# A two-layer mixer on eight cores: bias off the early fold, products walked another way, x2 as ninth expert, maxima split by tokens, smaller masks, new orders

### What is the reference?

```python
xn = layernorm(x)                                   # x: 2 x 1024 x 128
s  = linear_attention(xn)                           # elu + 1 kernel, 16 heads of 8
# feed-forward of layer 0, for each token by itself
h = rmsnorm(xn, gamma1)
q = (h @ Wq + bq)                                   # 16 heads x 8
k, v = split((h @ Wdown + bdown) @ Wup + bup)       # 16 heads x 8 each
att = softmax(einsum('bthd,btgd->bthg', q, k) / sqrt(8))
out = einsum('bthg,btgd->bthd', att, v)
x2 = xn + (out @ Wo + bo)
h2 = rmsnorm(x2, gamma2)
gate = softmax(h2 @ Wg + bg)                        # 8 experts
y = x2 + einsum('btd,edf,bte->btf', h2, We, gate)
x = x + s * silu(y)
# layer 1: causal softmax attention with ALiBi and LoRA weights, times silu of a
# feed-forward (ternary weights, hidden 512, gelu, two layer norms)
xn = layernorm(x)
x = x + causal_attention(xn) * silu(ffn(xn))
```

### What does the change do?

- The folding of the weights waits for three loads and no longer for the broadcast of the bias `b_qkv` to 128 partitions; the bias is prepared in `token_bias`, later. VectorE normalises the first two tiles instead of ScalarE.
- `products_av` multiplies the same elements with d innermost (8 long, written at a stride of 16) instead of g (16 long, contiguous).
- The weighted experts take the whole gate factor (`wg`), `x2` becomes a ninth slice of `em`, and one reduction over nine replaces a reduction over eight and `add_x2`. The mean of squares takes its epsilon from a column beside `x2`, and its factor from the gains, so `mean_square` is gone.
- The maxima are split into parts while tokens are on the partitions (128x8), then all three parts are turned at once in bf16, and ScalarE copies the rows out.
- The mask product of a causal unit covers 260 columns in two matmuls instead of 386 in one.
- `normalise_hidden` moves from VectorE to GpSimd.
- The lists of calls of all engines are laid anew (one excerpt of four is shown).

```diff
-AT = [sum(WIDTH[:k]) for k in range(TP)]
+AT = [WIDTH[-1] + sum(WIDTH[:k]) for k in range(TP - 1)] + [0]
+MIXED = WIDTH[-1]
...
-        EARLY, LATE, L1W, OPS = 4, 2, 3, 4 + TP
+        EARLY, LATE, L1W, OPS = 3, 2, 3, 4 + TP
...
+            def normalise(t):                                   # VectorE
+                v.wait_ge(root, 1)
+                nc.vector.tensor_scalar(xs[:, t, :], x_sb[:, t, :], mv[:, t, 0:1], rstd[:, t:t + 1],
+                                        ALU.subtract, ALU.mult).then_inc(xs_first, 1)
...
             def folded_weights():
...
-                nc.vector.tensor_scalar(w_ffn[:, D:2 * D], p_B[:, 0:D], g1, None, ALU.mult).then_inc(prep_ok, 1)
-                nc.vector.tensor_scalar(w_ffn[:, 2 * D:3 * D].rearrange("p (d g) -> p d g", d=HD),
-                                        by_place(p_B[:, D:2 * D]), g1, None, ALU.mult).then_inc(prep_ok, 1)
+                nc.vector.tensor_scalar(w_ffn[:, D:3 * D], p_B[:, 0:2 * D], g1, None, ALU.mult).then_inc(prep_ok, 1)
+
+            def token_bias():
+                v.wait_ge(bq_in, 16)
+                nc.vector.tensor_scalar(b_tok[:, 0:D], b_qkv[:, 0:D], scale, None, ALU.mult).then_inc(bias_tok, 1)
+                nc.vector.tensor_copy(b_tok[:, 3 * D:3 * D + E], b_qkv[:, 3 * D:3 * D + E]).then_inc(bias_tok, 1)
                 v.wait_ge(prep_ps, 2)
-                nc.vector.tensor_tensor(b_tok[:, D:2 * D], p_F[:, 0:D], b_qkv[:, D:2 * D], ALU.add).then_inc(prep_ok, 1)
-                nc.vector.tensor_tensor(b_tok[:, 2 * D:3 * D].rearrange("p (d g) -> p d g", d=HD), by_place(p_F[:, D:2 * D]),
-                                        by_place(b_qkv[:, 2 * D:3 * D]), ALU.add).then_inc(prep_ok, 1)
+                nc.vector.tensor_tensor(b_tok[:, D:3 * D], p_F[:, 0:2 * D], b_qkv[:, D:3 * D], ALU.add).then_inc(bias_tok, 1)
...
             def token_qkv(t):
...
+                v.wait_ge(bias_tok, 3)
...
-            def mean_square(t):
-                v.wait_ge(ss_ok, t + 1)
-                nc.vector.tensor_scalar(ms[:, t:t + 1], ss[:, t:t + 1], 1.0 / D, RMS_EPS, ALU.mult, ALU.add).then_inc(ms_ok, 1)
...
-                nc.vector.tensor_scalar(gc[:, t % 2, :], gr[:, t % 2, :], rms2[:, t:t + 1], None, ALU.mult).then_inc(gc_ok, 1)
+                need(v, em_ok, t - 1)
+                nc.vector.tensor_scalar(wg[:, t % 2, :], ge[:, t % 2, :], gr[:, t % 2, :], rms2[:, t:t + 1],
+                                        ALU.mult, ALU.mult).then_inc(gc_ok, 1)
...
             def combine(t):
                 v.wait_ge(em_ok, t + 1)
+                v.wait_ge(x2_ok, t + 1)
                 need(v, vg_ok, t)
-                nc.vector.tensor_reduce(c_acc, em[:, t % 2, :, :], AX.X, ALU.add).then_inc(sum_e, 1)
-            def add_x2(t):
...
-                nc.vector.scalar_tensor_tensor(c_acc, c_acc, gc[:, t % 2, :], x2[:, t % 2, :], ALU.mult, ALU.add).then_inc(acc_ok, 1)
+                nc.vector.tensor_reduce(c_acc, em[:, t % 2, :, :], AX.X, ALU.add).then_inc(acc_ok, 1)
...
             def minus_maxima(oct_):
-                mT = maxima_bank(oct_)
-                mp = mpart[:, oct_ % 2]
-                v.wait_ge(mT_ps, oct_ + 1)
...
-                nc.vector.tensor_scalar(mp[:, 0, :], mT, -1.0, None, ALU.mult).then_inc(mp_ok, 1)
...
+                n, lo = oct_ * OCT // H, oct_ * OCT % H
+                mp, own = mpart[:, oct_ % 2], m[:, n, lo:lo + OCT]
+                v.wait_ge(s_max, OCT * (oct_ + 1))
+                need(v, mT_ps, oct_ - 1)
+                nc.vector.tensor_scalar(mp[:, 0], own, -1.0, None, ALU.mult).then_inc(mrest_ok, 1)
...
             def transpose_maxima(oct_):
...
-                nc.tensor.transpose(maxima_bank(oct_), m[:, n, lo:lo + OCT], ident).then_inc(mT_ps, 1)
+                nc.tensor.transpose(maxima_bank(oct_), mpart[:, oct_ % 2].rearrange("p r j -> p (r j)"), ident_bf).then_inc(mT_ps, 1)
...
             def unit_exponents(u):
...
-                if causal:
-                    nc.tensor.matmul(e_bank(u)[:, 0:MASKED], ident_bf, mask_kq, start=True, stop=False)
                 for k in range(TP):
                     at, wide, first = (AT[k], WIDTH[k], FIRST_Q[k]) if causal else (k * P, P, 0)
                     last = nc.tensor.matmul(e_bank(u)[:, at:at + wide], ka[0:rows, piece, head, k * P:(k + 1) * P],
-                                            qa[0:rows, qt, head, first:],
-                                            start=not causal, stop=not causal or k == TP - 1)
+                                            qa[0:rows, qt, head, first:], start=not causal or k == 0, stop=not causal)
+                if causal:
+                    for lo, hi in ((0, AT[1] + MIXED), (AT[2], AT[2] + MIXED)):
+                        last = nc.tensor.matmul(e_bank(u)[:, lo:hi], ident_bf, mask_kq[:, lo:hi], start=False, stop=lo > 0)
...
             def weigh_experts(t):                               # ScalarE
-                s.wait_ge(ge_ok, t + 1)
+                s.wait_ge(gc_ok, t + 1)
...
+            def copy_maxima(oct_):                              # ScalarE
+                s.wait_ge(mT_ps, oct_ + 1)
...
+                nc.scalar.copy(mrows[:, oct_ % 2, :], maxima_bank(oct_)).then_inc(mrow_ok, 1)
...
             def products_av(t, part):                           # GpSimd
...
-                val = qkv[:, t % QKV_BUFS, 2 * D:3 * D].rearrange("p (d g) -> p d g", d=HD)
-                nc.gpsimd.tensor_tensor(prod[:, t % 2, 1, part * HALF:(part + 1) * HALF].rearrange("p (h d g) -> p h d g", g=H, d=HD),
-                                        w.unsqueeze(2).broadcast_to([P, half_h, HD, H]),
-                                        val.unsqueeze(1).broadcast_to([P, half_h, HD, H]), ALU.mult).then_inc(p2_ok, 1)
+                val = qkv[:, t % QKV_BUFS, 2 * D:3 * D].rearrange("p (g d) -> p g d", d=HD)
+                nc.gpsimd.tensor_tensor(prod[:, t % 2, 1, part * HALF:(part + 1) * HALF].rearrange("p (h d g) -> p h g d", g=H, d=HD),
+                                        w.unsqueeze(3).broadcast_to([P, half_h, H, HD]),
+                                        val.unsqueeze(1).broadcast_to([P, half_h, H, HD]), ALU.mult).then_inc(p2_ok, 1)
...
             statistics(0)                                       # VectorE's list, its first calls
             fold_weights()
             folded_weights()
+            normalise(0)
+            normalise(1)
+            token_bias()
             statistics(1)
             token_qkv(0)
+            token_qkv(1)
             output_bias_parts()
-            token_qkv(1)
             scores_max(0)
...
```

More of the change, by code:

```diff
@@ L266, in mixer_kernel @@
                              "y_ps", "y_ok", "thy_ok", "gy_ok"))
-        s_ps, s_max, mrest_ok, mT_ps, mp_ok = (sem(n) for n in ("s_ps", "s_max", "mrest_ok", "mT_ps", "mp_ok"))
+        s_ps, s_max, mrest_ok, mp_ok, mT_ps, mrow_ok = (sem(n) for n in ("s_ps", "s_max", "mrest_ok", "mp_ok", "mT_ps", "mrow_ok"))
         m_in = [sem(f"m_in{i}") for i in range(UNITS // OCT)]
@@ L321, in maxima_bank @@
         def maxima_bank(oct_):
-            return s_bank[BANK_ORDER.index(("maxima", oct_)) % 2][0:OCT, 0:P]
+            return s_bank[BANK_ORDER.index(("maxima", oct_)) % 2][0:PARTS * OCT, 0:P // 2].bitcast(BF16)
         def wait_bank(eng, kind, i):
@@ L389, in maxima_rows @@
                 for part in range(PARTS):
-                    sp.wait_ge(mp_ok, 3 * oct_ + part + 1)
+                    sp.wait_ge(mrow_ok, oct_ + 1)
                     sp.dma_start(qa[row + part:row + part + 1, qt, lo:lo + OCT],
-                                 mpart[:, oct_ % 2, part, :]).then_inc(m_in[oct_], 16)
+                                 mrows[part * OCT:(part + 1) * OCT, oct_ % 2, :]).then_inc(m_in[oct_], 16)
             def store_output(qt):
@@ L814, in _ @@
             weighted(0, 1)
+            normalise_heads(0)
+            elu(1)
+            ffn_bias(0)
+            token_qkv(3)
+            weighted(1, 0)
+            key_value_sums()
             sums(1)
-            normalise_heads(0)
             sums_inverse(1)
-            key_value_sums()
             scores_max(2)
             scores_shift(2)
-            token_qkv(3)
-            weighted(1, 0)
             weighted(1, 1)
-            ffn_bias(0)
-            mean_square(0)
             linear_quotients(0)
             normalise_heads(1)
+            gate_logits(0)
+            ffn_bias(1)
             sums(2)
-            gate_logits(0)
             logits_max(0)
-            linear_quotients(1)
             gate_factor(0)
-            ffn_bias(1)
+            sums_inverse(2)
             token_qkv(4)
-            sums_inverse(2)
             weighted(2, 0)
@@ L855, in _ @@
             shift1(0)
+            linear_quotients(2)
+            scores_max(4)
+            sums(3)
+            scores_shift(4)
+            sums_inverse(3)
             weighted(3, 1)
[L857 to L860, removed]
             normalise_heads(3)
-            combine(1)
-            add_x2(1)
```

(269 more changed lines are left out.)

290 lines of the change are left out of this document (144 added, 146 removed).

### What does the profiler show before the change?

How to read it: one execution, slowest core, us unless ns; L and a number is a source line. 1 busy time by engine, 2 the same in 40 slices (tenths; PEclk the granted TensorE clock), 3 DMA queues, 4 the chain that set the end, 5 groups by cost and what they waited for, 6 DMA issues and landing times.

```text
span 177.3 us, 3626 instructions; the slowest of 8 cores (174.0 to 177.3 us)
## 1 busy us (share of the span) xinstructions
PE 143.9 (81%) x1101; PEld 99.2 (56%) x1101; DVE 136.2 (77%) x392; ACT 91.8 (52%) x275; POOL 85.9 (48%) x63
## 2 busy tenths in 40 slices
PE   0075999999998989995971885879889989899981
PEld 0041777797784847582830642316546665777770
DVE  2176956899988979899799999586999998786122
ACT  2105424505364645574757564455656986347740
POOL 8308698499999999999967021101010110000000
PEclk9999999999999999999998588555999999999997
DMA  4829900000000000002101454000002313100000
GB/s 92 126 69 298 215 6 0 4 0 0 0 2 0 0 4 0 5 21 44 67 31 61 133 141 97 33 0 4 1 0 93 111 27 102 42 1 5 4 18 16
DMA packets 8133, 8.30 MB, mean 47 GB/s; under 512 B 4237, under 2 KB 6990, under 8 KB 8102
## 3 DMA queue, kind: packets, MB, share of 16 engines
q1 hardware_dynamic: 7538, 7.50, 15.6%
q10 hardware_dynamic: 576, 0.56, 2.4%
HBM read 6.51 MB, written 1.51 MB: 45 GB/s over the span
## 4 chain that ended last, share of the span: by engine, by line
PE 34%; POOL 31%; DVE 15%; issue 11%; DMA 5%; ACT 1%; ACTq 0%; SPq 0%; DVEq 0%; POOLq 0%
POOL prod L1947 17%; POOL prod L1938 9%; PE p_S L1242 5%; DMA b_qkv<-in_b_qkv 4%; PE p_M L1150 4%; PE p_C L1165 3%; PE p_M L1271 3%; DVE m L737 3%; PE p_F L1290 2%; PE p_M L1268 2%; DVE prod L734 2%; POOL rms L1953 2%; PE p_C L1300 1%; POOL rstd L1957 1%; PE p_X L1214 1%
## 5 line engine op out<-in xcount | busy, mean ns | idle before, releaser
L1947 POOL TENSOR_TENSOR prod<-att,qkv 128x1024 f32<-128x1024 f32 x16 | 37.3, 2347 | 0.0
L1938 POOL TENSOR_TENSOR prod<-qkv 128x1024 f32<-128x1024 f32 x16 | 30.6, 1929 | 4.5 <-DVE qkv L540 4.5
L1165 PE MATMUL p_C<-prod,w_a 128*128 128x256 f32 x128 | 30.5, 391 | 0.0
L1706 ACT ACTIVATE prod<-p_M 128x386 f32<-128x386 f32 (+1 forms) x42 | 21.2, 537 | 10.1 <-PE p_M L1271 8.9
L1165 PEld LDWEIGHTS p_C<-prod,w_a 128*128 128x128 f32 x128 | 24.5, 197 | 3.1
L734 DVE CUSTOM_DVE_ANT_0 prod<-p_S,masks 128x512 f32<-128x512 f32 x32 | 21.0, 687 | 4.5 <-PE p_S L1242 4.4
L1242 PE MATMUL p_S<-ka,qa 75*128 75x512 bf16 x48 | 19.4, 415 | 4.7 <-DVE m L734 3.2
L568 DVE TENSOR_REDUCE p_B<-prod 128x64 f32<-128x1024 f32 x16 | 19.2, 1218 | 1.0 <-POOL prod L1947 0.8
L1663 ACT ACTIVATE em<-p_M,ge 128x128 f32<-128x128 f32 x64 | 18.4, 499 | 2.6 <-issue 2.4
L1150 PE MATMUL p_M<-w_b,x_T 128*128 128x512 f32 x32 | 17.9, 689 | 0.0
L1271 PE MATMUL p_M<-qa,ka 78*128 78x128 bf16 (+5 forms) x168 | 15.4, 219 | 0.3 <-ACT prod L1706 0.2
(11 more groups left out here) (213 smaller groups left out, 285.6 us busy)
## 6 DMA issues: line engine op xcount, KB each, us to landing
ka<-split_k SPq DMA_DIRECT2D x24, 96.0 KB
w_c<-in_w_c SPq DMA_DIRECT2D x1, 768.0 KB
split_k<-parts_k SPq DMA_DIRECT2D x6, 128.0 KB, 1.8
w_b<-in_w_b SPq DMA_DIRECT2D x1, 644.0 KB
split_q<-parts_q SPq DMA_DIRECT2D x18, 32.0 KB, 1.7
qa<-split_q SPq DMA_DIRECT2D x2, 288.0 KB
x_sb<-in_x SPq DMA_DIRECT2D x1, 384.0 KB, 9.1
b_ffn<-in_b_ffn SPq DMA_DIRECT2D x1, 320.0 KB
```

Of the source, the lines that this page charges most:

```text
L1165: last = nc.tensor.matmul(c_sc.rearrange("p (h g) -> p h g", g=H), ident, products[:, d], start=(d == 0), stop=(d == HD - 1))
L1706: nc.scalar.activation(pr[:, u % (2 * QUAD), 0:wide], e_bank(u)[:, 0:wide], ACT.Exp).then_inc(e_ok, 1)
L1938: nc.gpsimd.tensor_tensor(dst[:, :, d, :], q[:, :, d].unsqueeze(3).broadcast_to([P, H, HD // 2, H]), k[:, d, :].unsqueeze(1).broadcast_to( ...
L1947: nc.gpsimd.tensor_tensor(prod[:, t % 2, 1, part * HALF:(part + 1) * HALF].rearrange("p (h d g) -> p h d g", g=H, d=HD), w.unsqueeze(2).br ...
```

### What were the times without the change?

| | |
|---|---|
| median of 3 runs | 179.89 us (178.58 to 184.06) |
| profiled execution: its time | 179.1 us |
| its span, slowest core | 177.3 us |
| spans of the cores | 174.0 to 177.3 us |
| PE busy | 143.9 us (81%) |
| DVE (VectorE) busy | 136.2 us (77%) |
| ACT (ScalarE) busy | 91.8 us (52%) |
| POOL (GpSimd) busy | 85.9 us (48%) |
| chain that ended last, by engine | PE 34%, POOL 31%, DVE 15%, issue 11%, DMA 5% |

### What was expected?

It took GpSimd's token attention to bound the kernel up to about 96 us, then the exchange between VectorE, ScalarE and TensorE; gains of 3 + 3 + 2 = 8 us gave 172.0 us, range 166 to 179.5.

### What happened to the run time?

The edit cost 1.4% of the run time.

The changed kernel takes 1.014 times the time of the kernel before, 95% interval 1.0108 to 1.0171: slower, by less than 2%. The medians of five executions each are 185.06 us against 179.17 us, but in three of the five of the changed kernel the cores of one die showed a lower granted clock and took longer, and the ratio goes by the other two, of 181.66 and 181.9 us. The profiled one is that of 181.66 us, with a slowest core of 179.8 us against 177.3 us.

The account below looks back on a forecast made before the run.

Parts of the forecast that it names:

- the ninth expert's longer reduction: Token loop: the ninth expert trades an addition for a longer reduction, 0.2 us per token, counted within the other gains.
- The strongest rival it named: GpSimd's strided product output and experts waiting for the whole gate factor: 184 us; slower by over 2% had 0.06.
- the products' strided output: GpSimd's weighted products, written at a stride of 16 in runs of eight: 2.9 us instead of 2.35, 9 us over 16.
- the experts' wait for the whole factor: Token loop: experts waiting for the whole gate factor add to the strided output's cost; no size of its own.
- The start: Before the token products: first product at about 14.5 us instead of 16.69, second token's gap closed; 3 us, a little discounted.
- The gap ahead of the second token: Start: the 1.45 us gap ahead of the second token's products closes as well.
- The walk: GpSimd's weighted products in the loop: 2347 ns towards 1929 ns, 16 times 0.4 us is 6.5 us, perhaps 3 through.
- The tail: After the token loop: cheaper maxima and mask products, hidden normalisation off VectorE; about half reaches the end, 2 us.
- The four operations on the maxima: Tail, VectorE: about 0.28 us each, 24 in all, should halve over 128x8, 3 us of VectorE.
- the mask products: Tail, TensorE: 386 to 260 columns in two pieces, some 0.07 us of 0.36, 32 times, 2 us of TensorE.
- the hidden normalisation: Tail: it leaves VectorE; no size of its own was given.

### Why was the prediction wrong?

It said 172 us, 8 us less, as the sum of 3 us at the start, 3 us in the loop over the tokens and 2 us in the tail, and gave 77% to a gain of over 2%, 17% to a change within 2% either way and 6% to a loss of over 2%. The kernel became 1.4% slower (interval 1.1% to 1.7%). The stretches below are the start, up to the instant that makes the fourth token tile's q, k and v, the loop, from there to the last reduction over the experts, and the tail, from there to the end, each the median over the cores.

**The main cause.** The step that failed is the one that dismissed the new gate factor. The change makes the whole factor (gate, reciprocal and root) of the eight experts in one VectorE operation of 128x8, fp32, from SBUF to SBUF; the prediction counted the ninth expert's longer reduction in place of an addition as a gain of 0.2 us for each token, and gave this operation no price. It took 1.3 us in the mean, eight times, and up to 2.1 us, where the kernel before had an operation of 0.21 us. It stood until GpSimd's product had ended: it ended within 0.03 us of a product's end in 40 of 64 cases on the eight cores, and took 0.29 us with no product running. With the eight multiplications moved to ScalarE, the order of the calls kept and the experts still waiting for the whole factor, the loop over the tokens shrank from 88.5 to 80.7 us, 7.7 us. With the same operation added to the kernel before, unread, that kernel took 183.6 us in place of 178.92 us (1.027 times, 1.020 to 1.035). Either is more than the whole loss of 2.5 us on the slowest core. No run took GpSimd's products away from over the operation; that it waits for them is read from where it ends.

A rule of the Trainium skill bears on it (SBUF — State Buffer, section "Who interferes with whom"): GpSimd has no ports of its own but VectorE's second pair, and a VectorE operation in a two-port mode and a GpSimd operation lock each other out for the length of an instruction. By the same section of the Trainium skill `tensor_scalar` can enter such a mode. Its conditions are, by the Trainium skill, VectorE: DVE Perf Modes, section "What auto-detection actually checks", a single source and a destination in SBUF with outermost sizes, those of 1 left aside, both even or equal. The traces agree for fp32 and eight elements in the length of the wait: 0.29 us alone, up to 2.52 us behind products. Ports and modes themselves stand in no trace. The 128x1 operation on the same scalars did not wait: it took 0.21 us each time. Which of form, size and mode decides was not taken apart further.

A second case was in sight, untouched by the change: the 128x16 multiplication that builds the heads' denominators (kernel before, then kernel after, duration in ns).

```profile
L501 DVE TENSOR_SCALAR bdks<-w_a,kv_sum x1: 407/407/407, 39.3 to 39.3; 128x16 f32<-128x16 f32 x1
```

```profile
L511 DVE TENSOR_SCALAR bdks<-w_a,kv_sum x1: 1987/1987/1987, 38.3 to 38.3; 128x16 f32<-128x16 f32 x1
```

It stood under GpSimd's products in both kernels. Before, on all eight cores, it ended 0.03 us behind the end of the product that it had begun under, after 0.41 to 1.17 us, by how much of that product was left. After, it began 0.06 to 0.08 us before the end of one product and lasted, 1.98 to 1.99 us, to the end of the next. So the trace of the kernel before held the sign. A second sign in it was a subtraction of 1x128, both operands in SBUF, under the first product (GpSimd ran that one to 18.62 us; the subtraction ended at 18.77 us):

```profile
16.93 1.84 DVE L513 TENSOR_TENSOR b_rest<-b_row,b_parts 1x128 f32<-1x128 f32 x1
```

**The strongest rival it named was the wrong one.** It feared the products' strided output, at 2.9 us apiece. They took 1.98 us. It mentioned the experts' wait for the whole factor, but as a wait in the chain, not as VectorE's own time; with that wait kept and the long operation gone, the loop was 2.6 us quicker than before the change (80.7 for 83.3 us).

**The start was right, and somewhat more.** Forecast 3 us; the fourth token's q, k and v came 3.8 us earlier. On the slowest core the first product started at 13.28 us, not at 14.5 us; the second part of x had landed after 7.9 us where it had taken 9.1 us. That start varies: before the change it lay between 14.99 and 16.69 us, and the forecast went by the latest core. The gap ahead of the second token closed; the one ahead of the third, which stands behind VectorE's work on layer 1's weights, grew from 3.07 to 4.29 us.

**The walk was right.** Forecast: 2347 ns towards 1929 ns, 6.5 us of GpSimd, 3 us of it through. Measured: 1978 ns, and, with the long operation gone, putting the old walk back made the loop 2.8 us longer. That is all of the loop's gain. The ninth expert's 0.2 us for each token came as forecast in VectorE's time (one reduction of 1.36 us for one of 1.22 us and an addition of 0.36 us), but it is not seen in the loop: with the old walk and the multiplication on ScalarE the loop took 83.6 us, 0.3 us more than before.

**The tail was wrong in sign.** The terms themselves came close. The four operations on the maxima, which were to halve, went from about 0.28 us each to 0.17 to 0.19 us, and the mask products saved 1.2 us over 26 units, where 0.07 us each would have been 1.8 us. Forecast was a gain of 2 us, measured a loss of 2.5 us (52.35 to 54.9 us, median core), and it was there as well with the eight multiplications on ScalarE (54.6 and 54.9 us on the two cores with no late drop of the clock). One thing that differs is TensorE's granted clock. Stretches of the kernel before and of the kernel after (length, then busy us of PE, PEld, DVE, ACT, POOL, then the clock):

```profile
120.00:124.00 4.00, 4.00 (x31) 2.59 (x29) 2.60 (x8) 2.51 (x6) 0.54 (x1) 0.56 0.02 4
124.00:128.00 4.00, 3.34 (x57) 2.22 (x55) 3.72 (x11) 2.26 (x7) 0.00 (x0) 1.00 0.01 2
```

```profile
124.00:128.00 4.00, 4.00 (x31) 2.75 (x30) 3.16 (x8) 2.92 (x8) 0.00 (x0) 0.50 0.00 1
128.00:132.00 4.00, 4.00 (x54) 3.12 (x52) 2.69 (x7) 1.63 (x4) 0.55 (x1) 0.50 0.01 1
132.00:136.00 4.00, 4.00 (x55) 2.37 (x53) 3.37 (x7) 3.25 (x10) 0.00 (x0) 0.99 0.11 35
```

Before, the clock is back at its upper level, 2.4 GHz, about when the last reduction over the experts begins (125.0 us on that core). After, that reduction begins at 124.9 us and the clock stays at 1.2 GHz for 7.2 us more, in a stretch where TensorE is busy all the time. A price can be read from cores of one run: with the multiplications on ScalarE, four cores had one more stretch of 6.8 us at half clock, and their tails took 56.9 to 57.4 us against 54.6 and 54.9 us. Two cores of that run, 5 and 2, in the stretch in question:

```profile
140.00:148.00 8.00, 6.56 (x96) 4.37 (x87) 5.77 (x22) 5.52 (x12) 2.63 (x2) 1.00 0.13 39
```

```profile
140.00:148.00 8.00, 6.90 (x85) 4.99 (x81) 5.45 (x20) 5.05 (x10) 2.63 (x2) 0.76 0.14 39
```

That is some 0.3 us for each us at half clock, and by it 7.2 us cost an estimated 2.3 us. But that drop came later in the tail. Right behind the last reduction, where the changed kernel has it, the kernel before shows a lower price. On its core 2 the clock stayed at half for 3.2 us from that reduction on:

```profile
121.90:125.10 3.20, 3.20 (x45) 2.31 (x43) 2.99 (x7) 1.72 (x5) 0.00 (x0) 0.50 0.01 1
```

Its tail took 52.95 us, where the seven cores whose clock was back by then took 52.2 to 52.5 us. That is about 0.2 us for each us, and an estimated 1.4 us for 7.2 us. So the clock accounts for an estimated 1.4 to 2.3 us of the tail's loss of 2.5 us. This is argued from the traces; no kernel was run that holds the clock. It leaves open the rest, and why the savings in the tail, worth 2 us by the forecast, show up nowhere. Two changes that no run separates can have eaten them: the hidden normalisation takes 2.08 us on GpSimd where VectorE took 0.54 us, twice, and the orders of the units are new.

Together, from the medians over cores: 3.8 us gained at the start and 2.6 us in the loop without the long operation, 7.7 us lost to that operation and 2.5 us in the tail. The median core went from 175.2 to 179.1 us. The slowest core, which sets the time, lost 2.5 us, as the cores after lie closer together.

### What carries over to other kernels?

Before a small SBUF-to-SBUF operation is added to VectorE in a stretch where GpSimd is nearly always busy, price it by the length of GpSimd's instruction, not by its own: eight elements cost up to 2.1 us here. Look in the trace for small operations that take many times what their shape takes elsewhere and that end with a GpSimd instruction; one element for each partition (0.21 us each time), or ScalarE (0.30 us for the eight), was a way out here. And fewer and shorter instructions on an engine are no gain in themselves: compare its busy time before and after as well.

### What did the runs show of the hardware that was not expected?

- A VectorE `tensor_scalar` of 128x8 fp32 in SBUF, 0.28 to 0.29 us with GpSimd idle, took up to 2.52 us under GpSimd products of 2.35 us, and 2.10 us under those of 1.98 us. It mattered when it began. Begun 0.24 us or more before the end of a product, it was done within 0.05 us of that end; begun 0.09 to 0.20 us before the end, with the next product queued, it went on to the end of the next in 22 of 24 cases (eight cores of the changed kernel and of the kernel before with the operation added). The 128x1 form of it took 0.21 us throughout.
- GpSimd multiplies the same 128x1024 fp32 elements in 1978 ns or 2347 ns, by the walk alone. The quicker walk has one operand standing still innermost, even with runs of eight and a strided output.
- GpSimd's `tensor_scalar` of 128x512 fp32 took 2084 ns, VectorE's 535 ns.
- TensorE's clock at half for 6.8 us, in a stretch where a core that kept the full clock had TensorE busy 6.55 of 6.9 us, cost 2.0 to 2.8 us.
